# Gated rows of an attention stage split into single rows and a part inside the loop; a residual sum on TensorE

### Which function is being tuned?

```python
x = L0_attn_x                                            # [8, 512, 128], float32
x = x + 0.5 * moe(_layernorm(x))                         # 8 experts, top 2
x = x + scan_layer(_layernorm(x))                        # conv, gates, chunked scan, output projection
x = x + 0.5 * moe(_layernorm(x))
x = x + 0.5 * gated(_layernorm(x))                       # the first gated layer
x = x + attention(_layernorm(x))                         # 16 heads of 8, causal
x = x + 0.5 * gated(_layernorm(x))
def gated(x):                                            # token shift, then
    xr, xk = mu_r * x + (1 - mu_r) * x_prev, mu_k * x + (1 - mu_k) * x_prev
    return sigmoid(xr @ W_r.T) * (square(relu(xk @ W_k.T)) @ W_v.T)
```

### Which lines change?

In the scan, TensorE adds X (a product with the identity) into the bank of the output product, and ScalarE copies the bank to X in place of VectorE's sum. In the last block, rows 0 and 1 go through the first gated layer singly, row 2 between the first two steps of scores, and rows 3 to 7 inside the loop, with `misc` as the bank of all their products. VectorE's sums of gathered rows, GpSimd's gathers and the statistics of these rows move with them. The gate's sigmoid is computed as a hyperbolic tangent, 0.5 * (1 + tanh(x / 2)), with the table set that holds the exponential too; the loads of other tables go.

```diff
@@ -817,18 +825,18 @@
                                 dve.wait_ge(gate_ready, b + 1)
                                 some_wait(dve, projected, b)
                                 nc.vector.tensor_tensor(FG[:], mp[:], GATE[:], ALU.mult).then_inc(fg_ready, 1)
-                                dve.wait_ge(projected, b + 1)
-                                dve.wait_ge(x_plus, b * TPB + TPB)
-                                xb = X[:, bass.ds(b * TPB, TPB), :].rearrange("p t d -> p (t d)")
-                                nc.vector.tensor_tensor(xb, op[:], xb, ALU.add).then_inc(x_done, 1)
 
                         over_batches(dve, body, unroll=True)
-                        dve.wait_ge(x_done, B)
+
+                        def x_copy(b):
+                            act.wait_ge(projected, b + 1)
+                            xb = X[:, b * TPB:(b + 1) * TPB, :].rearrange("p t d -> p (t d)")
+                            nc.scalar.activation(xb, op[:], ACT.Copy).then_inc(x_done, 1)
...
+                            if b is not None and b > 0:
+                                x_copy(b - 1)
...
+                        x_copy(B - 1)
...
+                                some_wait(pe, x_done, b)
+                                pe.wait_ge(x_plus, b * TPB + TPB)
+                                nc.tensor.matmul(op[:], IDENT, X[:, b * TPB:(b + 1) * TPB, :].rearrange("p t d -> p (t d)"),
+                                                 start=True, stop=False)
                                 pe.wait_ge(fg_ready, b + 1)
-                                some_wait(pe, x_done, b)
                                 for u in range(TPB):
                                     last = nc.tensor.matmul(op[:, u * P:(u + 1) * P], FG[:, u * P:(u + 1) * P],
-                                                            OUTP[:], start=True, stop=True)
+                                                            OUTP[:], start=False, stop=(u == TPB - 1))
                                 last.then_inc(projected, 1)
...
-            PAIR = 2
+            EARLY = 3
-                ln0 = layernorm(n + "ln0", c, tiles=PAIR * TPB)
-                gather, combine_vector, x_summed, GB = combine(combine_n, c)
+                ln0 = layernorm(n + "ln0", c)
+                gather, _, x_summed, GB, (first_sum, second_sum) = combine(combine_n, c)
...
-                kp0, tp0 = scoret
-                rp0, vp0 = ctxp, misc
+                kp0, tp0, rp0 = ([early] * EARLY + [misc] * (B - EARLY) for early in (scoret[0], scoret[1], ctxp))
+                vp0 = misc
...
-                        for q in range(2):
-                            sum_rows(2 * q)
-                            sum_rows(2 * q + 1)
-                            stats0(q)
-                            ln0.finish(dve, nc.vector, q, q)
+                        def sum_row(b):
+                            sum_first(b)
+                            sum_second(b)
+                            stats0(b)
+
+                        sum_row(0)
+                        ln0.finish(dve, nc.vector, 0, 0)
+                        sum_row(1)
+                        ln0.finish(dve, nc.vector, 1, 1)
                         add_gated0(0)
+                        stats(0)
+                        ln.finish(dve, nc.vector, 0, 0)
+                        sum_first(2)
+                        sum_second(2)
                         add_gated0(1)
-                        stats(0)
+                        z_low(0)
                         stats(1)
-                        ln.finish(dve, nc.vector, 0, 0, span=2)
-                        sum_rows(4)
-                        add_gated0(2)
-                        add_gated0(3)
-                        sum_rows(5)
-                        z_low(0)
+                        dve.wait_ge(xn0_ready, TPB)
                         stats0(2)
                         for w in range(2):
                             low(0, w, score[0][:, w, :])
                         ln0.finish(dve, nc.vector, 2, 0)
-                        z_low(1)
                         for p in range(NP):
                             pair_max(0, p)
                         max_rows(0)
-                        sum_rows(6)
-                        sum_rows(7)
-                        stats0(3)
-                        add_gated0(4)
-                        add_gated0(5)
+                        z_low(1)
+                        sum_row(3)
                         for p in range(NP):
                             pair_max(1, p)
                         max_rows(1)
-                        add_gated0(6)
-                        add_gated0(7)
+                        add_gated0(2)
                         for s in range(STEPS):
                             b, g = s // GROUPS, s % GROUPS
                             for p in range(NP):
@@ -1278,8 +1295,16 @@
                                     stats(b + 2)
                                 if g == 1 and b > 0 and p == 3:
                                     stats2(b - 1)
+                                if g == 2 and b + 4 < B and p == 0:
+                                    sum_first(b + 4)
+                                if g == 2 and b + 4 < B and p == 2:
+                                    sum_second(b + 4)
+                                if g == 2 and b + 4 < B and p == 4:
+                                    stats0(b + 4)
                                 if g == 3 and b + 2 < B and p == 2:
                                     z_low(b + 2)
+                                if g == 3 and EARLY <= b + 3 < B and p == 3:
+                                    add_gated0(b + 3)
                                 if s + 2 < STEPS:
                                     pair_max(s + 2, p)
                                 if p == 3 and s > 0:
...
-                            nc.vector.scalar_tensor_tensor(out=TMP[:], in0=vp0[:], scalar=0.5, in1=R2[:, b % 2, :],
-                                                           op0=ALU.mult, op1=ALU.mult).then_inc(gated0, 1)
+                            nc.vector.scalar_tensor_tensor(out=TMP[:], in0=R2[:, b % 2, :], scalar=1.0, in1=vp0[:],
+                                                           op0=ALU.add, op1=ALU.mult).then_inc(gated0, 1)
                             dve.wait_ge(gated0, b + 1)
                             xb = X[:, b * TPB:(b + 1) * TPB, :].rearrange("p t d -> p (t d)")
-                            nc.vector.tensor_tensor(xb, xb, TMP[:], ALU.add).then_inc(x0_done, 1)
+                            nc.vector.scalar_tensor_tensor(out=xb, in0=TMP[:], scalar=0.25, in1=xb,
+                                                           op0=ALU.mult, op1=ALU.add).then_inc(x0_done, 1)
...
-                        nc.scalar.preload_act_table(ACT.Sigmoid)
+                        nc.scalar.preload_act_table_set(EXP_TANH)
...
+                            nc.scalar.activation(R2[:, b % 2, :], rp0[b][:], ACT.Tanh, scale=0.5).then_inc(r0_ready, 1)
...
@@ -1407,16 +1435,15 @@
                                              ONES[:, 0:1].broadcast_to([P, 2 * TPB * HA]), ACT.Copy).then_inc(zeros_set, 1)
                         act.wait_ge(pads_set, 1)
 
-                        def gated_pair(q):
-                            rows = range(PAIR * q, PAIR * (q + 1))
-                            for b in rows:
-                                normalise0(b)
-                                z0_copy(b)
-                            for b in rows:
-                                gates0(b)
-
-                        gated_pair(0)
-                        gated_pair(1)
+                        def gated_row(b):
+                            normalise0(b)
+                            z0_copy(b)
+                            gate_k0(b)
+                            square0(b)
+                            gate_r0(b)
+
+                        gated_row(0)
+                        gated_row(1)
                         normalise(0, range(TPB))
                         z_copy(0)
                         for w in range(2):
@@ -1424,10 +1451,12 @@
                         act.wait_ge(zeros_set, 2)
                         v_copy(0, scoret[0][:])
                         normalise(1, range(TPB))
+                        normalise0(2)
                         z_copy(1)
-                        gated_pair(2)
-                        gated_pair(3)
-                        nc.scalar.preload_act_table_set(LN_EXP)
+                        z0_copy(2)
+                        gate_k0(2)
+                        square0(2)
+                        gate_r0(2)
                         act.wait_ge(mask_ready, 1)
                         for s in range(STEPS):
                             b, g = s // GROUPS, s % GROUPS
@@ -1440,6 +1469,16 @@
                                     cn_copy(b - 1)
                                 if g == 1 and b + 1 < B and u == 4:
                                     v_copy(b + 1, misc[:])
```

(157 more changed lines are left out.)

### Where does the old version spend its time?

How to read it: one execution, slowest core, us unless ns; L and a number is a source line. 1 busy time by engine, 2 the same in 40 slices (tenths; PEclk the granted TensorE clock), 3 DMA queues, 4 the chain that set the end, 5 groups by cost and what they waited for, 6 DMA issues and landing times. The chain is left out here.

```text
span 1267.7 us, 20169 instructions
## 1 busy us (share of the span) xinstructions
PE 993.8 (78%) x6596; PEld 746.4 (59%) x6596; DVE 848.8 (67%) x1782; ACT 560.8 (44%) x1090; POOL 415.3 (33%) x815
## 2 busy tenths in 40 slices
PE   3479999945666644699999616679999999999986
PEld 3369999942223234599999615355555555555445
DVE  7667777734888776777777446637676676676636
ACT  1023333324556421233333244236666665665575
POOL 0064444227876100544443177211033033031011
PEclk9999999986988955699999958599999999999998
DMA  8312222211110011122222221414434434434202
GB/s 275 100 46 56 55 56 55 47 55 33 31 29 26 0 34 34 36 53 55 55 55 51 84 68 51 131 30 119 118 93 139 121 93 129 118 84 140 66 12 67
DMA packets 86518, 91.97 MB, mean 73 GB/s; under 512 B 20624, under 2 KB 57616, under 8 KB 86352
## 3 DMA queue, kind: packets, MB, share of 16 engines
q1 hardware_dynamic: 77328, 72.05, 19.4%
q0 software_dynamic: 9088, 18.63, 6.3%
HBM read 61.01 MB, written 30.67 MB: 72 GB/s over the span
## 5 line engine op out<-in xcount | busy, mean ns | idle before, releaser
L504 POOL DMA_INDIRECT m_XB<-xs_scratch,m_TOKEN x156 | 167.1, 1071 | 342.4 <-POOLq L286 164.0
L1364 ACT ACTIVATE a_PT<-a_scoret 128x512 f32<-128x512 f32 x320 | 185.0, 603 | 143.0 <-PE a_scoret L1519 113.2
L1160 DVE TENSOR_REDUCE a_RAW<-a_score 128x4 f32<-128x1024 f32 x128 | 154.9, 1215 | 102.4 <-PE a_score L1509 68.3
L1506 PE MATMUL a_score<-a_KPAD,a_Q 128*128 128x512 f32 x320 | 150.3, 477 | 19.3 <-DMA a_KPAD<-qk_scratch 16.4
L532 DVE TENSOR_TENSOR m_H<-m_up,m_G 128x512 f32<-128x512 f32 x156 | 107.1, 687 | 83.6 <-issue 72.6
L577 ACT ACTIVATE m_G<-m_gp 128x512 f32<-128x512 f32 x156 | 93.6, 600 | 150.2 <-PE m_gp L616 150.2
L669 POOL DMA_INDIRECT c_GB<-ys_scratch,SLOT x128 | 126.4, 987 | 101.6 <-issue 37.1
L633 PE MATMUL m_yp<-W,m_H 128*128 x1248 | 152.2, 275 | 1.9 <-DVE m_H L532 1.9
L1519 PE MATMUL a_scoret<-a_QPAD,a_K 128*128 128x512 f32 x320 | 150.0, 470 | 4.7 <-ACT a_PT L1364 2.8
L633 PEld LDWEIGHTS m_yp<-W,m_H 128*128 128x128 f32 x1248 | 146.2, 192 | 2.2 <-issue 2.2
L190 POOL TENSOR_TENSOR a_ln_m<-a_ln_ST 128x4 f32<-128x4 f32 (+1 forms) x15 | 3.4, 229 | 337.2 <-DVE a_ln_ST L170 337.2
(11 more groups left out here) (323 smaller groups left out, 2098.8 us busy)
## 6 DMA issues: line engine op xcount, KB each, us to landing
ys_scratch<-m_Y SPq DMA_DIRECT2D x78, 128.0 KB, 1.8
qk_scratch<-a_HI SPq DMA_DIRECT2D x32, 256.0 KB, 3.3
a_Q<-qk_scratch SPq DMA_DIRECT2D x32, 256.0 KB
a_K<-qk_scratch SPq DMA_DIRECT2D x32, 256.0 KB
a_KPAD<-qk_scratch SPq DMA_DIRECT2D x128, 48.0 KB
a_QPAD<-qk_scratch SPq DMA_DIRECT2D x128, 48.0 KB
WS<-in_w_dram SPq DMA_DIRECT2D x2, 2048.0 KB, 12.8
xs_scratch<-m_XN SPq DMA_DIRECT2D x16, 256.0 KB, 2.4
```

Of the source, the lines that this page charges most:

```text
L504: nc.gpsimd.indirect_dma_start(XB[:, i % IN, t, :], None, XS, bass.IndirectOffsetOnAxis(ap=TOKEN[:, at:at + 1], axis=0)).then_inc(rows_in[ ...
L1160: nc.vector.tensor_reduce(out.rearrange("p o j -> p (o j)"), read, axis=AX.XY, op=ALU.max).then_inc(max_done, 1)
L1364: nc.scalar.activation(PT[:, s % 2, u, :], scoret[u % 2][:], ACT.Exp, scale=SCALE).then_inc(exp_done, 1)
L1506: last = nc.tensor.matmul(bank, Q[:, s % 2, qt * P:(qt + 1) * P], KPAD[:, s % 2, :, kb * P:(kb + 1) * P], start=True, stop=(qt != kb))
```

### How fast was the old version?

| | before |
|---|---|
| median of 3 runs | 1266.63 us (1260.44 to 1269.58) |
| profiled execution, own time | 1269.5 us |
| its span | 1267.7 us |
| TensorE busy | 993.8 us (78%) |
| VectorE busy | 848.8 us (67%) |
| ScalarE busy | 560.8 us (44%) |
| GpSimd busy | 415.3 us (33%) |

### Faster or slower?

New time over old: 0.975, so faster.

| | before | after |
|---|---|---|
| median | 1264.57 us | 1233.24 us (1232.52 to 1233.55) |
| profiled execution's span | 1267.7 us | 1231.3 us |

The ratio is 0.975, with a 95% interval of 0.9711 to 0.9789: 31 us faster.

A forecast was written before the change was run, and what follows sets the result against it. VectorE was taken to pace the scan, with GpSimd next, and TensorE the loop, after a serial way of gathers and gated rows. Terms -11 - 47 + 32 - 1 = -27 us gave 1239 us, between 1225 and 1254.

The forecast's parts named there:

- The way ahead of the loop: Last block before the attention loop: single early rows and fewer gated rows start the loop at 806, 47 us earlier.
- The loop: Attention loop: five rows moved in cost 24 us of TensorE products plus about 1.5 us per row, 32 us in all.
- its idle third: Attention loop: VectorE's additional work, some 5 us per row, fits into the time it is idle, adding nothing.
- The scan: Scan: VectorE loses 1.94 us per row of wait and sum; 1.5 counted for each of seven rows, 11 us gained.
- the next limit: Scan: GpSimd, busy 15.9 of 20 us, limits next, so 1.5 of the 1.94 us per row counts.
- The tail: After the loop: an activation table load goes away, about 1 us gained.
- The way to the slower side: Loop: each shared-bank handoff stops TensorE 1.5 us, six per row; loop grows 69 us, time about 1276 us; no chance given.

The follow-up runs named there:

- the packed kernel: The changed kernel with rows 2 to 7 put back ahead of the loop in pairs, the first step of scores before them: 1242.66 us, ratio 0.9829.
- the scan's part alone: The kernel before with only the scan's residual put on TensorE and the copy on ScalarE: 1257.74 us, ratio 0.9948 to the kernel before.

### Why was the prediction right, and where its terms were off?

The measured time, 1233 us, lies 6 us below the forecast of 1239 and inside the range. It came so close partly by luck: the scan gained 4 us less than forecast, and the way ahead of the loop 6 us more. The main cause: the gated rows' serial way ahead of the attention loop was cut from 130.7 to 77.5 us, and the five rows that went into the loop cost 33 us there, because in the loop little more than their TensorE products and about one microsecond of waits per row is paid. With the rows put back ahead of the loop, and the order there packed, the kernel took 1242.66 us, with 120.6 us ahead of the loop and a loop of 361.3: by the profiles the move is 43 us gained and 32.5 us paid, by the medians 9 us gained.

**The way ahead of the loop: forecast 47 us less, measured 53.** The walk along the single rows was right in kind: eight gathers, then gate, projection, store and reload, scores. (In the kernel before, rows 4 and 5 ran between the first two steps of scores, but rows 6 and 7 behind the second, right ahead of the loop.) The projection was forecast 44.7 us after the block's start (767 less 722.3) and came at 40.0 (755.03 less 715.01), the loop at 83.7 and came at 77.5. What the forecast left together was two effects. With the five rows put back and packed, the stretch took 120.6 us, 10 less than before; this is what the early single rows and the order earn. The other 43 us, against this order, come from the five rows leaving. In the packed kernel the chain of waits still runs along the gathers up to 799.63, so that the move takes GpSimd's gathers of the later rows off this way, too, not only products.

**The loop: forecast 32 us more, measured 33.** The products of a row were counted in full, 4.9 us, with 1.5 us of waits. The steps that carry the five rows take 262.2 us after, and 232.6 with the rows put back: 5.9 us per row. With half of the scan's gathers left out, where the loop is the same code, they take 259.2, or 5.3 us per row; TensorE's longest wait for score operands is 1.6 us there, and 2.4 us after. With most of these products left out, rows without a late load became 3.4 us shorter, of 3.9 us of durations taken out, so the products are paid nearly in full. The waits that are new in the loop are these two (TensorE's waits in the loop after: total, times, longest); 3.7 and 2.9 us, 1.3 per row, where the shared bank's next product needs VectorE or ScalarE to be done:

```profile
PE a_misc L1667 <- DVE a_ZL L1158: 3.7, 5, 0.7
...
PE a_misc L1659 <- ACT a_KR L1350: 2.9, 5, 0.6
```

VectorE's work did fit into its idle third, as forecast: it is busy 35.16 of 50 us in the loop, 33.16 before. Another 2.4 us come at the loop's start: 18.3 us from the first product to the first copy of the context, against 15.9 with the rows put back. There the products of 512 columns stand at 0.43 us apart in the chain up to 798.5, then at 0.23: the granted clock is 0.50 from 792.5 to 798.5, after a stretch in which TensorE was busy 19.6 of 35.5 us at a mean granted clock of 0.69. With the rows put back and packed the first six microseconds of the loop run at 1.00.

**The scan: forecast 11 us less, measured 7.** This is the step that was mis-sized. VectorE did lose the 1.94 us at the end of each row, the wait for the product and the sum. But the forecast let GpSimd take over as the limit at 1.5 us less per row, and the five rows with gathers together gained only 0.9 us (92.8 us against 93.7 between the first and the sixth of VectorE's gate products, one per row); the last two distances gained 3.6 and 1.9. The freed time went into a new wait: VectorE comes sooner to the rotation, a later step of the row, and waits there for the projection's products (6.8 us in these five rows, 2.3 before), and ScalarE waits for products of that projection too (15.2 us, 6.2 before). In the last four of the five these products run wholly or in part at half clock, behind a wait of TensorE for VectorE. One such row after, and one of the kernel with the rows put back and packed, whose scan is the same code, at full clock:

```profile
358.60 2.08 PE L942 MATMUL s_pdt<-s_XC,s_INP 128*128 128x512 f32 x2 [4.34 <-DVE s_XC L796]
360.47 1.71 PE L942 MATMUL s_pv<-s_XC,s_INP 128*128 128x512 f32 x2
```

```profile
357.64 1.13 PE L942 MATMUL s_pdt<-s_XC,s_INP 128*128 128x512 f32 x2 [3.46 <-DVE s_XC L796]
358.60 1.02 PE L942 MATMUL s_pv<-s_XC,s_INP 128*128 128x512 f32 x2
```

So the forecast took GpSimd for the next limit and left TensorE's clock out. Over the five rows the mean granted clock of a row is 0.82 to 0.91, before as after, and at the same clock a row is 0 to 0.3 us shorter after (18.9 against 18.9 us at 0.82, 17.8 against 18.05 at 0.90 to 0.91). Where it is 1.00 the changed scan is faster: two such rows with all gathers, in the packed kernel, took 16.35 and 16.47 us. The distance that gained 3.6 us is of this kind, 17.86 us at 0.90 before and 14.22 at 1.00 after. With half of the scan's gathers left out the five rows took 89.6 us, 0.9 to 3.6 us less than in the five profiles with all of them, so at most a few microseconds are GpSimd's. No run set the clock by itself; whether the clock is the cause, or goes down with a wait that is the cause, stays open.

**The tail: forecast 1 us less, measured 2.** The table load between the loop's last exponential and the first copy of the last gated layer is gone. ScalarE there, before:

```profile
1222.49 0.60 ACT L1369 ACTIVATE a_CTX<-a_ctxp 128x512 f32<-128x512 f32 x1 [1.41 <-PE a_ctxp L1535]
1223.11 1.28 ACT L1451 ACT_TABLE_LOAD   x1
1224.40 0.60 ACT L1386 ACTIVATE a_Z<-a_scoret 128x512 f32<-128x512 f32 x1
```

After, the copy follows at once:

```profile
1188.38 0.60 ACT L1397 ACTIVATE a_CTX<-a_ctxp 128x512 f32<-128x512 f32 x1 [1.41 <-PE a_ctxp L1582]
1188.94 0.60 ACT L1414 ACTIVATE a_Z<-a_scoret 128x512 f32<-128x512 f32 x1
```

The tail is 47.3 us before, 46.8 with the scan's part alone, and 44.8 to 45.7 in the five kernels with the tangent. The Trainium skill, "ScalarE: Activation LUTs", section "Table sets: the hidden batching unit", has the tangent in the exponential's set; the trace agrees, as no load stands between the two here. The gate now runs between the loop's exponentials as well, and ScalarE loads no table after 715.0.

**The way to the slower side did not come about.** It asked for six stops of 1.5 us per row at the shared bank. The hand-overs are spread over steps in which scores and weighted sums lie between them, and only the two waits above were left, 1.3 us per row in place of 9. That the spreading is the reason was not tried with the hand-overs set close together.

### What carries over to other kernels?

A piece of work that runs serially ahead of a saturated loop is worth moving into it when its time ahead is mostly latency: inside it is charged at the busy engine's rate (here 5.9 us a row, against 8.6 ahead when packed: 43 us by five rows). This was so with the hand-overs spread, with other products between them. Before crediting such a move with the whole gain, put the work back and pack it well: of the 24 us that the last block and the tail gained here, the move made 9, the earlier start, the order and the tail 15. An engine relieved of a wait gains only up to the next ring of engines that holds it: the scan lost 1.94 us of VectorE's time per row and gained 0.2 in each row with gathers. Price that ring, with TensorE at the clock that its rows show, before counting the wait as gained.

### What did the runs show of the hardware?

The loop of 32 steps, the same code, took 367.4 us in one profiled execution and 360.2 to 361.4 in three others. The difference lies for the most part in single steps: a wait of 2 to 3 us for score operands on TensorE, followed by some 3 us at half clock (granted 0.52 from 867 to 870 with most of the five rows' products left out), makes a step 2 to 5 us longer (there 16.9 us, where the same step of the next two rows takes 12.4 and 13.6). Such steps hid, in a single run, some 3 of the 17 us (five rows of 3.4) that leaving products out gave back; the distances of single steps showed it where the total did not.

In the scan, the same products of TensorE took 10.9 us per row at a granted clock of 1.00 and 13.2 to 13.8 us at 0.82, and a row with gathers took 16.4 us in place of 18.9 to 19.4. One profile of five had two rows at 1.00 and the others none, so a gain of a microsecond per row there has to be read at equal clock.
